# Two heads' score products set two steps apart, with the max products in a new order

### Which function is being tuned?

```python
xn = layernorm(layernorm(x)) * gamma
q, k, v = heads(xn @ Wq), heads(xn @ Wk), heads(xn @ Wv)     # 8 x 16 x 1024 x 64
q, k = rotary(q) * 64 ** -0.5, rotary(k)
sim = einsum("bhid,bhjd->bhij", q, einsum("bhnd,hde->bhne", k, W_bilinear))
x = x + (softmax(sim) @ v, heads joined) @ Wo
x = x + ffn(layernorm(x))      # ternary weights, 1024 wide, GELU, a second layernorm inside
```

### What does the change do?

Before, the two heads take turns at each part of the same tile, and a max product stands in the middle and at the end of each tile. After, each head has a list of 20 steps for a burst, and TensorE takes step by step one product of head 1 and one of head 0. Head 0's list begins with two max products and head 1's ends with two, so that head 0's scores of a tile come two or three steps behind head 1's. The order of the max products, the bank of each and all waits that count them follow the lists. The maxima rows, which SyncE sends in two parts (high and low) for each head, go for both heads in one transfer a part: two transfers a pair for four.

```diff
@@ -257,6 +257,13 @@
 RING = 8
 
 
+MAX = 4
+TILE = lambda jj: [(part, jj) for part in range(4)]
+STREAMS = (TILE(0) + [(MAX, 0)] + TILE(1) + TILE(2) + [(MAX, 1)] + TILE(3) + [(MAX, 2), (MAX, 3)],
+           [(MAX, 0), (MAX, 1)] + TILE(0) + [(MAX, 2)] + TILE(1) + [(MAX, 3)] + TILE(2) + TILE(3))
+MAX_ORDER = [(e, jj) for step in zip(*STREAMS) for e, (what, jj) in zip((1, 0), step) if what == MAX]
+
+
 def has(t):
 
     return t >= 0, -1 <= t <= T - 2, t <= T - 3
@@ -332,9 +339,9 @@
             for t in range(PAIRS * loops + 1, T):
                 span(t, t, t // PAIRS)
 
-        def bank_of(n, e):
-
-            return (X[0], X[1], M)[(2 * (n % 4) + e) % 3]
+        def bank_of(e, jj):
+
+            return (X[0], X[1], M)[MAX_ORDER.index((e, jj)) % 3]
 
         def rows(e):
             return slice(e * DH, (e + 1) * DH)
@@ -405,10 +412,7 @@
                     for part, made in enumerate((nm_hi, nm_lo)):
                         wait(sp, made, t + 2)
                         at_rest()
-                        for e in two:
-                            row = e * DH + part
-                            sp.dma_start(NM[(k + 1) % 2][row:row + 1, :].bitcast(F),
-                                         nmt[e * TILES:(e + 1) * TILES, part, :].bitcast(F)).then_inc(nm_in, 16)
+                        sp.dma_start(NM[(k + 1) % 2][part:part + DH + 1:DH, :].bitcast(F), nmt[:, part, :].bitcast(F)).then_inc(nm_in, 16)
                 if attn:
                     store_z(t, 0)
             pairs(sp, span)
@@ -516,7 +520,7 @@
                             keys(0)
                         if prep:
                             wait(act, nm_turned, t + 2)
-                            wait(act, nm_in, 64 * (t + 1))
+                            wait(act, nm_in, 32 * (t + 1))
                             nc.scalar.activation(nmt[:, 0, :], X[1][0:16, 0:P], ACT.Copy).then_inc(nm_hi, 1)
                         if proj:
                             keys(1)
@@ -556,13 +560,12 @@
                 attn, prep, proj = has(k)
                 u = k % 2
                 for q in range(QUADS):
-                    for jj in range(4):
+                    for e, jj in MAX_ORDER:
                         n = 4 * q + jj
-                        for e in two:
-                            if prep:
-                                wait(dve, x_made[e], 16 * (t + 1) + n + 1)
-                                nc.vector.reduce_max(mx[1 - u][:, e, n // 2, n % 2:n % 2 + 1], bank_of(n, e)[:, :], axis=AX.X)\
-                                    .then_inc(x_red[e], 1)
+                        if prep:
+                            wait(dve, x_made[e], 16 * (t + 1) + n + 1)
+                            nc.vector.reduce_max(mx[1 - u][:, e, n // 2, n % 2:n % 2 + 1], bank_of(e, jj)[:, :], axis=AX.X)\
+                                .then_inc(x_red[e], 1)
                     if q == 0:
                         if proj:
                             rotate(t, K)
@@ -622,15 +625,16 @@
                     nc.tensor.matmul(out, KH[u][rows(e), keys], QL[u][rows(e), q], start=False, stop=False)
                 else:
                     if n == 0:
-                        wait(pe, nm_in, 64 * (t + 1))
+                        wait(pe, nm_in, 32 * (t + 1))
                     nc.tensor.matmul(out, onesr[rows(e), :], NM[u][rows(e), q], start=False, stop=True).then_inc(s_made[e], 1)
 
-            def max_score(k, t, v, n, e):
-
-                i, q, pp = 2 * (n % 4) + e, n // 4, t + 2
+            def max_score(k, t, v, q, jj, e):
+
+                i, n, pp = MAX_ORDER.index((e, jj)), 4 * q + jj, t + 2
                 attn, _, proj = has(k)
                 if i >= 3:
-                    wait(pe, x_red[1 - e], 16 * (t + 1) + 4 * q + (i - 3) // 2 + 1)
+                    of, at = MAX_ORDER[i - 3]
+                    wait(pe, x_red[of], 16 * (t + 1) + 4 * q + at + 1)
                 elif q == 0 and i == 0:
                     wait(pe, hi_made[Q], t + 2)
                     wait(pe, hi_made[K], 2 * (t + 1) + 2)
@@ -640,7 +644,7 @@
                 elif q and i == 1:
                     wait(pe, x_red[1], 16 * (t + 1) + 4 * q)
                 elif q and not proj:
-                    wait(pe, x_red[i // 2], 16 * (t + 1) + 4 * q - i // 2)
+                    wait(pe, x_red[1], 16 * (t + 1) + 4 * q - (1 if i == 0 else 2))
                     if q == 1 and i == 2:
                         wait(pe, inv_made, 2 * (t - 1) + 2)
                     if q == 3 and i == 2:
@@ -659,7 +663,7 @@
                     wait(pe, v_copied, 2 * pp + 1)
                     wait(pe, inv_made, 2 * t + 1)
                 tile, part = n // 2, n % 2
-                nc.tensor.matmul(bank_of(n, e)[:, :], QH[v][rows(e), tile * P:(tile + 1) * P], KH[v][rows(e), cols(part)],
+                nc.tensor.matmul(bank_of(e, jj)[:, :], QH[v][rows(e), tile * P:(tile + 1) * P], KH[v][rows(e), cols(part)],
                                  start=True, stop=True).then_inc(x_made[e], 1)
 
             def sums(t, h):
@@ -675,21 +679,12 @@
                 w = W[p // 2 % 2]
                 order = [(xp, wp, c) for xp, wp in ((0, 0), (1, 0), (0, 1)) for c in range(KT)]
                 for q in range(QUADS):
-                    for jj in range(4):
-                        n = 4 * q + jj
-                        if attn:
-                            for part in two:
-                                for e in two:
-                                    score(t, u, n, e, part)
-                        if prep:
-                            max_score(k, t, 1 - u, n, 0)
-                        if attn:
-                            score(t, u, n, 1, 2)
-                            score(t, u, n, 0, 2)
-                            score(t, u, n, 1, 3)
-                            score(t, u, n, 0, 3)
-                        if prep:
-                            max_score(k, t, 1 - u, n, 1)
+                    for step in zip(*STREAMS):
+                        for e, (what, jj) in zip((1, 0), step):
+                            if what == MAX and prep:
+                                max_score(k, t, 1 - u, q, jj, e)
+                            if what != MAX and attn:
+                                score(t, u, 4 * q + jj, e, what)
 
                     if proj and q < 2:
                         for c in two:
@@ -700,13 +695,13 @@
                                 if p == 0:
                                     pe.wait_ge(xt_in, 16 * (b + (k + 2) // PAIRS - k // PAIRS + 1))
                                 wait(pe, lo_made[K], 2 * (t + 1) + 1)
-                                wait(pe, x_red[1], 16 * (t + 1) + 3)
+                                wait(pe, x_red[1], 16 * (t + 1) + 2)
                             elif q == Q and c == 0:
                                 if not prep:
                                     wait(pe, sin_made[K], 2 * pp + 1)
-                                wait(pe, x_red[1], 16 * (t + 1) + 7)
+                                wait(pe, x_red[1], 16 * (t + 1) + 6)
                             else:
-                                wait(pe, x_red[0], 16 * (t + 1) + n + 1)
+                                wait(pe, x_red[1], 16 * (t + 1) + 4 * q + 3)
                                 if q == Q and not prep:
                                     wait(pe, sin_made[K], 2 * pp + 2)
                             base = 2 * P * (1 - q) + P * (p % 2)
@@ -720,9 +715,9 @@
                             if c == 0:
                                 if not prep:
                                     wait(pe, sin_made[Q], 2 * pp + 1)
-                                wait(pe, x_red[1], 16 * (t + 1) + 11)
+                                wait(pe, x_red[1], 16 * (t + 1) + 10)
                             else:
-                                wait(pe, x_red[0], 16 * (t + 1) + n + 1)
+                                wait(pe, x_red[1], 16 * (t + 1) + 4 * q + 3)
                                 if not prep:
                                     wait(pe, sin_made[Q], 2 * pp + 2)
                             for a in two:
@@ -738,9 +733,9 @@
                                 if c == 0:
                                     if not prep:
                                         wait(pe, v_copied, 2 * pp + 1)
+                                    wait(pe, x_red[1], 16 * (t + 1) + 14)
+                                else:
                                     wait(pe, x_red[1], 16 * (t + 1) + 15)
-                                else:
-                                    wait(pe, x_red[0], 16 * (t + 1) + 16)
                                     if not prep:
                                         wait(pe, v_copied, 2 * pp + 2)
                                 nc.tensor.matmul((M if c == 0 else X[0])[:, :], WB[:, p, :], rot[K][:, cols(c)],
```

### What did one profiled run look like?

The page is one execution under the profiler, slowest core; times in us unless marked ns, Lnnn a source line. Parts: engine busy times, 40 slices in busy tenths (PEclk is TensorE's granted clock), DMA queues, the critical chain, the costliest instruction groups (busy, mean ns, idle before and its releaser), DMA issues. The chain is left out here.

```text
span 4025.2 us, 71060 instructions
## 1 busy us (share of the span) xinstructions
PE 3621.2 (90%) x22106; PEld 2261.5 (56%) x22106; DVE 2893.2 (72%) x4456; ACT 1716.8 (43%) x3109; POOL 2787.4 (69%) x1383
## 2 busy tenths in 40 slices
PE   0113999999999999999999999999999999699999
PEld 0002555555555555555555555555555555488888
DVE  4555677777777777777777777777777777399998
ACT  1000344444444444444444444444444444355555
POOL 0111688888888888888888888888888889422222
PEclk9998999999999999999999999999999999899999
DMA  5223111111111111111111111111111102133332
GB/s 207 94 94 121 47 60 69 51 49 54 69 51 54 48 69 48 49 51 69 54 48 51 74 49 58 72 52 52 48 74 48 56 33 80 53 95 95 101 94 74
DMA packets 180728, 273.45 MB, mean 68 GB/s; under 512 B 18720, under 2 KB 113568, under 8 KB 173984
## 3 DMA queue, kind: packets, MB, share of 16 engines
q1 hardware_dynamic: 162720, 244.06, 17.1%
q10 hardware_dynamic: 17664, 25.17, 1.7%
HBM read 131.28 MB, written 69.73 MB: 50 GB/s over the span
## 5 line engine op out<-in xcount | busy, mean ns | idle before, releaser
L439 POOL TENSOR_TENSOR prob_sum<-prob_sum,prob 128x1024 f32<-128x1024 f32 x768 | 1890.4, 2461 | 315.1 <-ACT prob L494 278.7
L494 ACT ACTIVATE prob<-scores 128x512 f32<-128x512 f32 x2048 | 1109.8, 596 | 1027.6 <-PE scores L626 996.5
L564 DVE TENSOR_REDUCE row_max<-max_scores 128x1 f32<-128x512 f32 x1536 | 1009.1, 685 | 469.6 <-PE max_scores L662 465.9
L780 PE MATMUL attn_out<-prob,v 128*64 128x512 f32 x4096 | 929.2, 595 | 0.0
L622 PE MATMUL scores<-q_lo,k_hi 64*128 64x512 f32 x2048 | 613.7, 390 | 0.0
L662 PE MATMUL max_scores<-k_hi,q_hi 64*128 64x512 f32 x1536 | 602.6, 394 | 11.2 <-DVE k_lo L593 5.5
L626 PE MATMUL scores<-neg_max,ones_rows 64*128 64x512 f32 x2048 | 607.0, 396 | 2.3 <-DMA neg_max<-neg_max_parts 2.2
L543 DVE RECIPROCAL sum_inverted<-shared 128x512 f32<-128x512 f32 x128 | 429.6, 3357 | 247.1 <-PE shared L668 247.0
L780 PEld LDWEIGHTS attn_out<-prob,v 128*64 128x64 f32 x4096 | 285.4, 137 | 562.0 <-issue 560.1
L614 PE MATMUL scores<-q_hi,k_hi 64*128 64x512 f32 x2048 | 475.4, 443 | 4.5 <-issue 3.3
L618 PE MATMUL scores<-q_hi,k_lo 64*128 64x512 f32 x2048 | 424.4, 391 | 6.7 <-issue 6.7
(11 more groups left out here) (125 smaller groups left out, 5164.1 us busy)
## 6 DMA issues: line engine op xcount, KB each, us to landing
w_group<-w_parts SPq DMA_DIRECT2D x32, 1536.0 KB, 6.4
k_swapped<-sin_products SPq DMA_DIRECT2D x256, 128.0 KB, 2.0
q_swapped<-sin_products SPq DMA_DIRECT2D x256, 128.0 KB, 2.1
attn_normalised<-z_stage SPq DMA_DIRECT2D x128, 256.0 KB, 2.0
v<-attn_normalised SPq DMA_DIRECT2D x64, 512.0 KB, 4.0
x_turned_parts<-xt_parts ACTq DMA_DIRECT2D x16, 1024.0 KB, 4.5
xt_batch<-x_turned_parts SPq DMA_DIRECT2D x8, 2048.0 KB, 10.7
x_in<-in_x SPq DMA_DIRECT2D x16, 512.0 KB, 3.7
```

Of the source, the lines that this page charges most:

```text
L439: nc.gpsimd.tensor_tensor(psums[half][:, :, :], a, prob[:, n % RING, :, :], ALU.add).then_inc(added, 1)
L494: nc.scalar.activation(prob[:, n % RING, e, :], S[e][n % 2][:, :], ACT.Exp).then_inc(exped[e], 1)
L564: nc.vector.reduce_max(mx[1 - u][:, e, n // 2, n % 2:n % 2 + 1], bank_of(n, e)[:, :], axis=AX.X)\
L780: nc.tensor.matmul(O[rows(e), :], V[k // 2 % 2][:, j, col:col + DH], prob[:, n % RING, e, :], start=j == 0, stop=j == 7).then_inc(pv_made[ ...
```

### How long did it take before?

| | |
|---|---|
| median of 3 runs | 4025.57 us (4019.56 to 4026.67) |
| profiled execution, its own time | 4026.95 us |
| its span | 4025.2 us |
| mean granted clock of TensorE | 0.991 |
| TensorE busy, matmuls | 3621.2 us (90%) |
| VectorE busy | 2893.2 us (72%) |
| GpSimd busy | 2787.4 us (69%) |
| ScalarE busy | 1716.8 us (43%) |

### Did it help?

The kernel now needs 1.8% less time.

The kernel after takes 3951.8 us (median of 4 runs, 3950.0 to 3954.59) against 4025.85 us: 74 us less, a ratio of 0.9819 with a 95% interval of 0.9805 to 0.9832. The profiled execution spans 3949.9 us, at a mean granted clock of 0.992 (before: 0.991).

What follows compares the result with a forecast made beforehand. The prediction took TensorE, 90% busy with in-order score bursts, to set the pace. It summed 49 us of bank waits, less 10 kept back, plus 10 for transfers: about 50 us less, 3975 us, range 3945 to 4012.

Steps and rivals of the forecast that it cites:

- the wait for score banks: At a burst's third key tile, which reuses the first tile's bank: waiting for ScalarE's exponential; most should go, 49 us.
- the transfers: At the first burst of a pair: two transfers fewer bring the maxima rows perhaps 0.15 us forward, 64 times, 10 us.
- the loss per burst: At the third key tile: about 0.19 us lost in each of four bursts in 64 pairs, 49 us.
- the part kept back: Out of the 49 us for score-bank waits, 10 us left as remaining short waits.
- The way to a slower kernel: At the burst's close: two max products delay their banks' next use and the maxima by 0.3 us; 4045 us, slower 0.08.

### Why the prediction held, and where its sizes were off

The forecast was 3975 us, within 3945 to 4012, and faster with a chance of 0.86. The kernel came out at 3951.8 us: on the forecast side, inside the range, with 74 us gained where 50 were forecast.

**The main cause is the wait for score banks, and it was named rightly.** A burst makes four score tiles for each of two heads, and a pair of heads has four bursts. A score bank holds a head's tile until ScalarE has taken its exponential, and each head's third tile of a burst reuses the bank of its first. In the kernel before both heads finish a tile nearly together, ScalarE needs about 1.1 us for the two exponentials, and the third tile wants the banks just then: the second exponential ends 2.48 us into the burst and both heads' third tiles start at 2.53 (medians of the second burst of a pair). With head 0's products set two or three steps behind head 1's, the exponentials end at the same times, 1.98 and 2.47 us, but head 1's third tile starts at 2.18, no longer held up by head 0's wait, and head 0's at 2.89. With the new order of products alone, the maxima rows still sent in four transfers, the kernel took 3978.44 us against 4030.3, 52 us less; by the lengths of the bursts the order brought some 50 us of the 74, and the transfers the rest. That the exponentials are what is waited for was shown without any change of order: with exponentials of half the columns in the old order the kernel took 3967.77 us against 4030.3, and the second to fourth burst of a pair fell from 4.97 to 5.05 us to 4.76 to 4.82, about as far as the new order takes them (4.79 to 4.83). The Trainium skill, "TensorEngine Tiling (Array Packing)", section Performance Considerations, warns that tiling speeds up TensorE and not the emptying of PSUM; in this trace the emptying takes nearly as long as the making, with two exponentials of 0.56 us against five steps of 0.23 for a tile of both heads.

**The size of this term: the loss per burst was right, the part kept back was not.** The forecast took 0.19 us a burst, 49 us, and kept back 10 us for short waits that might remain. Measured were about 50 us, and none of the kept-back waits appeared: the waits of the kernel after have no row in which a tile's first product waits for ScalarE. The margins at the third tile were 0.20 to 0.28 us for head 1 and 0.42 to 0.49 for head 0 (medians of each of the four bursts). A bank that came some 0.1 us late cost 0.2: in the kernel before, the step into the third tile took 0.35 us instead of 0.23, and the step behind it 0.34.

**The step that failed in size is the transfers.** SyncE sends the rows of maxima that the row products of the next pair subtract. The forecast said that two transfers fewer, two a pair for four, bring these maxima rows forward by some 0.15 us a pair, 10 us in all; no row and no run shows the 0.15 us. With the two transfers alone, in the old order, the kernel took 3999.24 us against 4030.3: 31 us less, and in the first burst of a pair 0.40 us. The step had no row for how long SyncE takes over one issue. In the kernel before one takes about 0.67 us, so four take 2.88 and the two of the kernel after 1.26, and the last rows come 1.6 us sooner. All of the wait goes, not a part of it: counted from the start of the product that transposes the maxima, the last issue ends at 2.14 us instead of 3.74, and the burst opens at 3.79. The Trainium skill, "Perfetto Trace Analysis", section Per-instruction lifecycle, says that the span shown for such a transfer is the issuing of its descriptors and not the moving of the data; the trace fits, since in the kernel before the row product, which brings the maxima rows into the first tile, starts 1.16 us after the last issue ends. The wait also had a second price that the forecast left out: where it was removed in the old order, the first burst gained 0.40 us in the median, but in the new order only 0.29 (5.13 to 4.84); by means, which a few long first bursts of 5.8 us and more blur, both gains are 0.36. Late rows make late exponentials, for which the third tile of the old order then waits: with the late rows the second exponential ends 2.89 us into the first burst, with the rows in time at 2.50, and head 0's third tile starts 0.05 us behind it in both. With the exponentials of half the columns, old order and four transfers, the first burst is 0.31 us longer than the second, against 0.41 in the kernel before.

**The way to a slower kernel did not come about in this order, but exists.** The forecast's danger was that the two max products at the burst's close delay the next use of their banks by 0.3 us in each burst; its 4045 us holds for one such delay a pair (19 us), while one in each of four bursts would be 77 us, near 4103. The stages behind the bursts kept their lengths within 0.02 us. With the two heads' lists made alike, a max product behind each tile, the row maxima began 1.46 us into the burst instead of 0.54 and the stage behind it waited for them: 4054.63 us, 24 us over the kernel before. What the two opening max products alone are worth in the kernel after wasn't tried, and no run measures the distance between the heads without moving max products too.

### What carries over to other kernels?

Where two streams share one engine that empties their banks, set them apart by about one emptying, so that the second stream comes back to its bank after the second emptying; the test is whether each bank's release lies ahead of its next use by the starts in the trace. Price a small transfer on a latency path by the issuing engine's own timeline, and count the issues: here joining two into one, at the same bytes, was worth 31 us of 4030. When products are reordered, look at every engine that drains them, the row maxima here as well as the exponentials.

### What did the runs show of the hardware?

A transfer of 4 KB (8 rows of 512 bytes into one) took SyncE a median of 0.67 us to issue, one of 8 KB (16 rows into two) 0.58 us, while the store of a whole 256 KB tile took 0.35 us: the time of an issue did not follow the bytes. The Trainium skill, "DMA: Bandwidth & Descriptors", section Issuing engines are not separate DMA queues, calls the time to initiate a transfer usually small beside the transfer; for these rows it wasn't, with 0.67 us for one issue and 2.88 for four against 1.16 us from the end of the last issue to the start of the product that waits for the rows.
